# Causal attention: zeros written by GpSimd over the exponentials instead of a mask product in PSUM

### Which function is being tuned?

```python
scores = jnp.einsum('bhqd,bhkd->bhqk', Q, K)
if masked:
    causal = jnp.triu(jnp.ones((xq.shape[1], sk), dtype=bool), k=1)
    scores = jnp.where(causal, -jnp.inf, scores)
att = jax.nn.softmax(scores / jnp.sqrt(sk), axis=-1)
out = jnp.einsum('bhqk,bhkd->bhqd', att, V)
...
a = _mha(inputs, inputs, inputs, Wk1, Wv1, Wq1, Wo1, bo1, masked=True)
a = _layernorm(inputs + a, g1, b1)
c = _mha(context_seq, context_seq, a, Wk2, Wv2, Wq2, Wo2, bo2, masked=False)
```

### What does the change do?

The mask products of a_exp go away on PE; its score products start their banks themselves, as in attentions b and c. POOL gets a part in a_exp: for each of the four banks it waits until ACT has written the exponentials (which is when the bank is empty) and writes 0 in pT, in place, where the key's index is above the query's, with one affine_select over 128 x 512 float32 elements. It counts these with a new semaphore, "causal". PE's a_av waits for that count instead of ACT's. The mask products in front of the maximum stay.

```diff
@@ POOL
+                elif stage == "a_exp":
+
+                    for j in range(4):
+                        banks.emptied(pool, stage, b, f"t{j}")
+                        o = pT[:, pt_turn["a", b] % 2, j, :, :]
+                        ch.do(pool.affine_select(out=o, in_=o, compare_op=ALU.is_ge, fill=0.0, base=0,
+                                                 pattern=[[0, 4], [1, P]], channel_multiplier=-1), sem("causal"))
@@ PE, a_exp
                         us = {i: banks.take(pe, stage, b, f"t{i}") for i in pair}
-                        if m == "a":
-                            for i in pair:
-                                mm_(us[i], identb[:, :], maskT[:, :, :].rearrange("p h q -> p (h q)"), start=True, stop=False)
                         for j in range(4):
                             for i in pair:
                                 r = 32 * i
-                                last = mm_(us[i][:, j * P:(j + 1) * P], qkT[r:r + n, b, 4 + j, :], q2T[r:r + n, b, j, :],
-                                           start=(m != "a"), stop=(j == 3 or m != "a"))
+                                last = one(us[i][:, j * P:(j + 1) * P], qkT[r:r + n, b, 4 + j, :], q2T[r:r + n, b, j, :])
@@ PE, a_av
-                        pe.wait_ge(*banks.freed(m + "_exp", b, f"t{j}"))
+                        if m == "a":
+                            pe.wait_ge(sem("causal"), 4 * b + j + 1)
+                        else:
+                            banks.emptied(pe, m + "_exp", b, f"t{j}")
```

### Where does the old version spend its time?

One profiled execution on the slowest core, in us unless ns is written; L12 is line 12 of the kernel. 1 busy time (PEld: TensorE's weight loads), 2 busy tenths in 40 slices (PEclk: granted clock), 3 DMA queues, 4 the chain that ended last, 5 costly groups with the idle time before them and its releaser, 6 DMA issues.

```text
span 578.8 us, 11391 instructions
## 1 busy us (share of the span) xinstructions
PE 435.7 (75%) x4145; PEld 275.0 (48%) x4145; DVE 386.2 (67%) x1082; ACT 319.6 (55%) x662; POOL 240.7 (42%) x384
## 2 busy tenths in 40 slices
PE   2577753576999469003999988997798998889886
PEld 1544432333676343003555666664355665557432
DVE  5647788642667766786756575788778678675742
ACT  2358754371655314723777777763566557777640
POOL 4716967295666750721310111146455573220100
PEclk9999565596999857556999998868699999796988
DMA  6820004500000000000000000000000000000000
GB/s 220 171 28 2 1 2 156 122 1 0 2 1 2 2 0 1 0 1 0 2 1 2 2 2 3 1 2 2 1 1 2 1 1 2 3 1 2 1 19 19
DMA packets 26002, 11.28 MB, mean 19 GB/s; under 512 B 16358, under 2 KB 22876, under 8 KB 25948
## 3 DMA queue, kind: packets, MB, share of 16 engines
q1 hardware_dynamic: 25948, 10.56, 7.3%
HBM read 10.03 MB, written 0.52 MB: 18 GB/s over the span
## 4 chain that ended last, share of the span: by engine, by line
PE 51%; DVE 24%; POOL 9%; ACT 8%; issue 5%; DMA 1%; SPq 1%; DVEq 0%; ACTq 0%
PE psum L687 11%; PE psum L867 6%; DVE qs L1668 4%; PE psum L852 4%; PE psum L853 4%; PE psum L854 4%; ACT phase L1074 2%; POOL work L632 2%; POOL rstd L547 2%; PE psum L1049 2%; PE psum L1001 2%; PE psum L983 2%; DVE z L1286 2%; PE psum L694 2%; PE psum L958 1%
## 5 line engine op out<-in xcount | busy, mean ns | idle before, releaser
L545 POOL TENSOR_SCALAR vr<-mv 128x1 f32<-128x1 f32 x88 | 19.3, 219 | 184.8 <-DVE mv L1280 184.2
L632 POOL TENSOR_TENSOR work<-work 128x512 f16<-128x512 f32 x64 | 72.5, 1157 | 40.8 <-ACT work L1135 40.8
L1668 DVE TENSOR_REDUCE qs<-psum 128x4 f16<-128x512 f32 x96 | 59.6, 689 | 8.4 <-PE psum L958 8.3
L1074 ACT ACTIVATE phase<-psum 128x1024 f16<-128x1024 f16 (+2 forms) x60 | 50.8, 859 | 25.6 <-PE psum L687 11.7
L1184 ACT ACTIVATE work<-psum 128x512 f32<-128x512 f32 x64 | 37.5, 594 | 45.6 <-PE psum L854 44.1
L1560 DVE TENSOR_TENSOR work<-work,psum 128x512 f32<-128x512 f32 x64 | 42.9, 685 | 23.2 <-ACT work L1184 20.0
L867 PE MATMUL psum<-wout,work 128*128 128x128 f16 x768 | 48.4, 222 | 10.9 <-POOL work L632 9.1
L852 PE MATMUL psum<-zTh,split 128*128 128x512 f16 x128 | 52.0, 406 | 2.5 <-DVE work L1560 1.5
L867 PEld LDWEIGHTS psum<-wout,work 128*128 128x128 f16 x768 | 45.6, 99 | 17.3 <-POOL work L632 11.0
L1239 ACT ACTIVATE phase<-psum 128x512 f32<-128x512 f32 x96 | 49.8, 609 | 6.6 <-PE psum L983 6.1
L547 POOL TENSOR_TENSOR rstd<-vr,mhalf 128x1 f32<-128x1 f32 x88 | 49.7, 565 | 7.3
(11 more groups left out here) (342 smaller groups left out, 995.5 us busy)
## 6 DMA issues: line engine op xcount, KB each, us to landing
stage_f<-in_L_ffn_W_in SPq DMA_DIRECT2D x1, 2048.0 KB, 10.0
stage_f<-in_L_ffn_w SPq DMA_DIRECT2D x1, 2048.0 KB, 8.6
x<-in_x SPq DMA_DIRECT2D x1, 512.0 KB, 4.2
c<-in_ctx SPq DMA_DIRECT2D x1, 512.0 KB, 5.5
w<-in_L_ffn_W SPq DMA_DIRECT2D x2, 256.0 KB
out<-x SPq DMA_DIRECT2D x8, 64.0 KB, 1.6
at<-in_L_ffn_w_up SPq DMA_DIRECT2D x1, 192.0 KB
at<-in_L_ffn_w_gate SPq DMA_DIRECT2D x1, 192.0 KB
```

The lines of the kernel that those rows point to most:

```text
L632: ch.do(pool.tensor_tensor(hidl[:, n % 2, k, :], act[:, n % 2, k, :], hidh[:, n % 2, k, :], ALU.subtract), sem("hid_low"))
L1074: ch.do(A(out, view(u), ACT.Copy), banks.freed(stage, b, name))
L1668: ch.do(v.tensor_reduce(groups(qs[:, b, :, 3 * DA:3 * DA + 1], 4)[:, j], u, AX.X, ALU.max, negate=True), free_of(stage, b, f"s{j}"))
```

### What were the times without the change?

| | |
|---|---|
| median of 3 runs | 581.49 us (580.33 to 581.75) |
| profiled execution | 580.78 us |
| its span in the profile | 578.80 us (1.98 around it) |
| mean granted clock of PE | 0.837 |
| PE busy | 435.7 us |
| DVE busy | 386.2 us |
| ACT busy | 319.6 us |
| POOL busy | 240.7 us |

### Did it help?

The edit saved 1.3% of the run time.

| | before | after |
|---|---|---|
| median, us (lowest to highest, runs) | 580.91 (580.09 to 581.75, 4) | 577.94 (572.80 to 582.48, 4) |
| profiled execution, span, us | 580.78, 578.8 | 581.47, 579.3 |
| first product of a_exp 0 to first of b_max 0, us | 50.05 | 46.24 |

The ratio is 0.9874, 95% interval 0.9836 to 0.9912: faster, by 5.1 to 9.5 us, which is under 2%. The ratio is made from undisturbed runs alone, which of after's four are the two at 574.41 and 572.80 us; the profiled execution is not one of these, so its total says nothing and its stretches are read one by one.

What follows compares the result with a forecast made beforehand. PE was taken to set the pace from 285 to 335 us, busy 49.85 of 50. Removing 11.0 us less 1.6, 2.0, 0.3 and 1.9 given back leaves 5.2, so 575.6 or 576.3; predicted 576.0, range 570 to 583.

Steps and rivals of the forecast that it cites:

- What is removed: PE in a_exp: without mask products each of eight items loses 1.37 us, 11.0 us gross.
- the row of b_max: Second attention's 16 score products without masks, 0.35 us, taken as the price of a_exp without masks instead of 1.72.
- What is added: POOL in a_exp: 32 selects at 0.64 us, 20.5 us in all, hidden with 1.7 us to spare.
- The queue behind them: POOL's reciprocal roots and additions standing behind selects that wait for ACT, with DVE's normalisations waiting for them; costed at nothing.
- The give-backs: Places in the first attention where PE waits for ACT, DVE and banks; of 11.0 us removed, 5.2 stay.
- Step (1): Start, a_max of item 3: table load, item 0's exponentials and a copy hold PE; 1.6 us given back.
- Steps (2) and (3): Middle, item 2's value products, 2.0 us given back; end, a_wt of item 4, 1.9; DVE subtractions wait for ACT.
- Rival B: First attention: PE's clock falls for 4 to 11 us and takes most of the gain; about 579.7 us; chance 0.18.
- a clock under 1.00 between 285 and 330 us: Sign of being wrong, in the first attention's stretch: PE's granted clock falls, pointing to Rival B or C.
- A: First attention: ACT and DVE catch up and PE keeps all 11.0 us; 569.8 us, stretch 39; chance 0.08.
- C: First attention: clock falls to 0.86 or 0.77 and takes more than the gain; say 585 us; chance 0.11.
- D: POOL becomes the bound with selects at 1.8 us, slower from 1.39 us a select; 594 us; chance 0.04.

Runs made afterwards that it cites:

- e2: The changed kernel without POOL's selects, value products waiting for ACT's exponentials, causal cut missing; ratio to before 0.9877, stretch 46.25 us.
- e5: The changed kernel with three dense mask products, results overwritten, put into each half of a_exp of item 3; ratio to before 0.9889, stretch 45.34 us.
- e6: The changed kernel with ACT's exponential table load moved to the end of f1_out; ratio to before 0.9869, stretch 44.19 us.
- e10: e6 with the second attention's b_kv one place later in the order; ratio to before 0.9838, stretch 42.98 us.
- e8: The changed kernel with exponentials of items 2 to 7 computed for two of four heads only; one run, 571.29 us, stretch 43.20 us.
- e4: The changed kernel also without the mask products in front of the maximum; 573.34 us, ratio to before 0.9898, stretch 44.74 us.
- e1: The changed kernel again, unchanged, 12 runs; 573.58 us against 579.74 before, ratio 0.9910, stretch 46.08 us.
- e12: The changed kernel without any first-attention mask products, with the table load at the end of f1_out and b_kv later; 569.67 us, ratio to before 0.9812.
- e7: The changed kernel with each select done three times, each waiting for the one before; 602.78 us, ratio to before 1.0410.

### Why was the prediction right?

**What is removed, 1.37 us an item.** Right: an a_exp takes 0.35 us (item 4). The whole of 11.0 us could not be seen as such, since part is given back at once. At the full clock the stretch gave 5.4 us; as it ran, with the clock fall, 3.8 to 4.0. The estimate from the gap between products of 512 columns in the Trainium skill ("TensorE: Matmul & The Clock Gate", section Back-to-back issue gap), with the same share given back, came to 3.3 us for the stretch. At the full clock the row of b_max was the better price; the stretch as it ran would not tell the two apart.

**What is added, 0.64 us a select, hidden.** Right: 0.60 each in groups of four, 2.0 us of cover left where it is shortest (item 5, where the prediction had 1.7), and a stretch equal to that without selects (e2). The queue behind them was rightly costed at nothing: DVE's normalisations at 322.89 and 328.14 waited 0.55 and 0.53 us for POOL's roots, and 0.56 and 0.45 in e2.

**The give-backs, 5.8 of 11.0.** The sum was right and the places too; one term had a cause that was mostly another. At the full clock the stretch is 44.66 (e5 less its fall; e6 plus its 0.48 gives 44.67): 5.4 us gained where the steps said 5.2. Along the way, from a_exp 0 on, before the first row of an item was at 11.56 (item 2), 29.07 (item 4) and 47.05 (item 7); it is at 10.36, 27.32 and 41.67 (the last two in e5): gains of 1.2, 1.75 and 5.4 where the steps said 1.15, 1.9 and 5.7. Step (1) named the table load first and the exponentials and the copy behind it; of its 1.6 the load is worth 0.48 (e6), and the rest, 1.06, points to banks that DVE's reductions empty. Steps (2) and (3) hang on ACT through DVE's queue, as said: shown by e10 for the middle, and in part by e8, which took back 0.85 us there and 0.6 at the end.

**Rival B happened, in part.** The clock, which was to stay, fell once, behind waits of 0.2 to 0.35 us that the same place did not have before: 3.4 us at 1.2 GHz, worth 1.5. That left 3.8 to 4.0 of the 5.4 us in the stretch. The prediction named a clock under 1.00 between 285 and 330 us as a sign of being wrong, and that sign came; it set the failure at more than 4 us at half clock, and 3.4 is close to that. The cost of the fall was in no step of the sum. e4 shows what two falls do.

**The total.** 5.2 us of e1's 12 runs and 7.3 of the first four stand against 5.5 predicted (581.49 less 576.0). The stretch shows 3.8 to 4.0 of that, and the second attention and the layer behind it take nothing back (139.30 to 139.35 us, before 139.34), which the prediction had named as a way to fail. The remaining 1 to 3.5 us lie before the stretch or behind c_kv's start, where no work was changed and two executions of after differ by 5.7 us; whether the change has a part in them is not settled by these runs. That the total came out so near to 5.5 is therefore luck in part: the clock took 1.5 us of the gain inside the stretch, and about as much or more came from outside it. What makes the clock fall at one place and not at another is open as well: e6, with the waits of after, had no fall, e5, without them in the middle, had one at the end, behind a wait of 1.05 us that after and e6 have too without a fall; and in e12 a slice of 2 us in which PE was busy 0.89 was followed by none, one with 0.95 by a fall at 334.3.

**The other rivals.** A (39 us for the stretch) needed three more edits: e12 has 39.67. One of the reasons against A, that the table load can't move, was wrong: e6 moved it, for 0.48 us. C didn't come: the mean clock of the stretch was 0.96, not 0.86. D's price, 1.39 us a select, is bracketed by 0.60 (hidden) and 2.0 (e7, the bound).

### What carries over to other kernels?

Price a removed product by the row of the same group without it, not by its own duration: a full-height product between groups on different rows also keeps these from overlapping (1.72 us against 0.35). Then walk the order and ask at each place what the faster engine now waits for; here half of the gain went back to waits for DVE and ACT, much of it at subtractions in DVE's queue that wait for ACT's copies, and moving one stage's due time gave 1.2 us of it back. Where totals scatter by 1 to 2% with the clock, compare a stretch between two fixed instructions that every trace has on record: it repeated to 0.16 us.

### What did the runs show of the hardware that was not expected?

DVE's normalisation of a 128x128 f32 tile takes 0.34 us. Where it begins while POOL runs selects it takes 0.64 to 0.72: in after, 0.34 at 317.78, before the selects of that item, and 0.64 at 322.89, inside the group that began at 322.81. e1 and e6 repeat it, with 0.64, 0.64 and 0.72 at the same three instructions, and e2, without selects, has 0.34 or 0.35 at all of them. The Trainium skill ("SBUF — State Buffer", section on the two separate sides) has a GpSimd operation keep VectorE out for the whole of its instruction where both need the shared ports. The traces agree that VectorE is held up, not that it is for the whole: at 322.89 the select that ran had 0.52 us left (322.81 and 0.60) and the delay was 0.30, at 328.14 0.53 left and 0.30, at 332.82 the whole 0.60 and 0.38. It made about 1 us for DVE in the stretch, none of it on PE's path. Other work of DVE inside the same groups kept its time: the reductions from PSUM at 323.93 took 2.48 us for four, as in the earlier trace rows, and the statistics of a tile in SBUF 0.29 us at 329.61 as in e2. So this is no general price.
